# Queries, keys and values of a softmax over heads: stored by chunks, loaded tile by tile, values kept on chip

## The diff under test

Queries and keys are stored chunk by chunk, all three parts in one transfer, as soon as a chunk is split. Nothing is stacked in device memory: the queries of a chunk (2 buffers) and the keys of a tile (3 buffers) are loaded from `part_scratch` by 12 transfers of 8 rows each. The values stay on chip by token, and 4 transfers a turn copy them within the chip into the padded buffer, which is cleared once. ScalarE writes the high part straight from PSUM with the bias added, so the intermediate `full` is gone, and the order of the work of TensorE, VectorE and ScalarE in `project_narrow` goes by chunks. The clearing of `q_stack` and of `k_tile` is gone.

```diff
-def project_narrow(nc, n, wq, wk, wv, bq, bk, bv, q_stack, q_cleared, scratch, k_scratch, v_scratch):
+class HeadTiles:
+    K_BUFS = 3
+    def __init__(self, s):
+        self.q_stack = s.sb("q_stack", [P, 2, PAIRS_H, CW], BF16)
+        self.k_tile = s.sb("k_tile", [P, self.K_BUFS, PAIRS_H, P], BF16)
+        self.v_tok = s.sb("v_by_token", [P, NT, P])
+        self.v_pad = s.sb("v_padded", [P, 2, HEADS, 32])
+        self.q_loaded = [s.sem(f"q_loaded{b}") for b in range(2)]
+        self.k_loaded = [s.sem(f"k_loaded{b}") for b in range(self.K_BUFS)]
+        self.v_cleared = s.sem("v_padded_cleared")
+    def rows(self, scratch, which, t, par):
+        part = scratch[which, TERMS[t][which]]
+        return part.rearrange("(pair par d) x -> par d pair x", par=2, d=HD)[par]
+    def load_queries(self, eng, scratch, c):
+        for t in range(len(TERMS)):
+            for par in range(2):
+                r = 64 * par + HD * t
+                eng.dma_start(self.q_stack[r:r + HD, c % 2],
+                              self.rows(scratch, 0, t, par)[:, :, chunk(c)]).then_inc(self.q_loaded[c % 2], 16)
+    def load_keys(self, eng, scratch, g):
+        b = g % self.K_BUFS
+        for t in range(len(TERMS)):
+            for par in range(2):
+                r = 64 * par + HD * t
+                eng.dma_start(self.k_tile[r:r + HD, b],
+                              self.rows(scratch, 1, t, par)[:, :, tile(g % NT)]).then_inc(self.k_loaded[b], 16)
+def project_narrow(nc, n, wq, wk, wv, bq, bk, bv, tiles, scratch):
...
             @block.tensor
             def _(pe):
-                for i, (w, c) in enumerate(items):
-                    nc.tensor.matmul(acc[:, i], (wq, wk)[w], n[:, chunk(c)], start=True,
+                def project(i):
+                    w, c = items[i]
+                    if i >= 4:
+                        pe.wait_ge(rest_done, i - 3)
+                    nc.tensor.matmul(acc[:, i % 4], (wq, wk)[w], n[:, chunk(c)], start=True,
                                      stop=True).then_inc(projected, 1)
-                for g in range(4):
-                    pe.wait_ge(full_done, g + 1)
+                def project_values(g):
                     for j in range(4):
-                        last = nc.tensor.matmul(acc[:, g, tile(j)], n[:, tile(4 * g + j)], wv, start=True, stop=True)
-                    last.then_inc(projected, 1)
+                        last = nc.tensor.matmul(acc[:, 4 + g, tile(j)], n[:, tile(4 * g + j)], wv, start=True, stop=True)
+                    last.then_inc(v_projected, 1)
+                for i in range(4):
+                    project(i)
+                for g in range(NC):
+                    project_values(g)
+                for i in range(4, len(items)):
+                    project(i)
             @block.vector
             def _(dve):
-                for i, (w, c) in enumerate(items):
-                    dve.wait_ge(projected, i + 1)
-                    nc.vector.tensor_scalar(full[:, w, chunk(c)], acc[:, i], (bq, bk)[w], None,
-                                            ALU.add).then_inc(full_done, 1)
-                for i, (w, c) in enumerate(items):
-                    dve.wait_ge(full_done, i + 1)
+                def less_hi(i):
+                    w, c = items[i]
                     dve.wait_ge(hi_done, i + 1)
-                    nc.vector.tensor_tensor(rest[:, w, chunk(c)], full[:, w, chunk(c)], parts[:, w, 0, chunk(c)],
-                                            ALU.subtract).then_inc(rest_done, 1)
-                for i, (w, c) in enumerate(items):
+                    nc.vector.scalar_tensor_tensor(rest[:, w, chunk(c)], acc[:, i % 4], (bq, bk)[w],
+                                                   parts[:, w, 0, chunk(c)], ALU.add, ALU.subtract).then_inc(rest_done, 1)
+                def less_mid(i):
+                    w, c = items[i]
                     dve.wait_ge(rest_done, i + 1)
                     dve.wait_ge(mid_done, i + 1)
                     nc.vector.tensor_tensor(parts[:, w, 2, chunk(c)], rest[:, w, chunk(c)], parts[:, w, 1, chunk(c)],
                                             ALU.subtract).then_inc(lo_done, 1)
-                dve.wait_ge(v_cleared, 1)
-                for g in range(4):
-                    dve.wait_ge(projected, 8 + g + 1)
-                    for r in range(QUADS):
-                        src = acc[:, g].rearrange("p (t j r d) -> p t j r d", t=4, j=4, r=4)[:, :, :, r]
-                        shift = bv.rearrange("p (j r d) -> p j r d", j=4, r=4)[:, None, :, r].broadcast_to([P, 4, 4, HD])
-                        nc.vector.tensor_tensor(v_pad[:, 4 * g:4 * g + 4, 4 * r:4 * r + 4, HD * r:HD * r + HD], src, shift,
-                                                ALU.add).then_inc(v_read, 1)
+                def values(g):
+                    dve.wait_ge(v_projected, g + 1)
+                    nc.vector.tensor_tensor(tiles.v_tok[:, 4 * g:4 * g + 4], acc[:, 4 + g].rearrange("p (t e) -> p t e", t=4),
+                                            bv[:, None, :].broadcast_to([P, 4, P]), ALU.add).then_inc(v_read, 1)
+                for c in range(NC):
+                    less_hi(2 * c)
+                    less_hi(2 * c + 1)
+                    if c:
+                        values(c - 1)
+                    less_mid(2 * c)
+                    less_mid(2 * c + 1)
+                values(NC - 1)
             @block.gpsimd
             def _(pool):
-                nc.gpsimd.memset(v_pad[:], 0.0).then_inc(v_cleared, 1)
+                nc.gpsimd.memset(tiles.v_pad[:], 0.0).then_inc(tiles.v_cleared, 1)
             @block.scalar
             def _(act):
-                    act.wait_ge(full_done, i + 1)
-                    nc.scalar.activation(parts[:, w, 0, chunk(c)], full[:, w, chunk(c)], ACT.Copy).then_inc(hi_done, 1)
-                for i, (w, c) in enumerate(items):
+                def high(i):
+                    w, c = items[i]
+                    act.wait_ge(projected, i + 1)
+                    nc.scalar.activation(parts[:, w, 0, chunk(c)], acc[:, i % 4], ACT.Identity,
+                                         bias=(bq, bk)[w]).then_inc(hi_done, 1)
+                def middle(i):
+                    w, c = items[i]
                     act.wait_ge(rest_done, i + 1)
                     nc.scalar.activation(parts[:, w, 1, chunk(c)], rest[:, w, chunk(c)], ACT.Copy).then_inc(mid_done, 1)
-                act.wait_ge(q_cleared, 1)
-                for j in range(PARTS):
-                    stack_rows(act, 0, j)
-                act.wait_ge(stacked[0], 2 * len(TERMS) * 16)
+                for i in range(2):
+                    high(i)
+                for c in range(NC):
+                    middle(2 * c)
+                    middle(2 * c + 1)
+                    if c + 1 < NC:
+                        high(2 * c + 2)
+                        high(2 * c + 3)
+                act.wait_ge(stored[0], 32)
+                tiles.load_keys(act, scratch, 0)
             @block.sync
             def _(sp):
-                for j, done in enumerate((hi_done, mid_done, lo_done)):
-                    sp.wait_ge(done, len(items))
+                def store(c):
                     for w in range(2):
-                        sp.dma_start(scratch[w, j], parts[:, w, j]).then_inc(stored[j], 16)
-                    stack_rows(sp, 1, j)
-                sp.wait_ge(v_read, NT)
-                sp.dma_start(v_scratch, v_pad[:].rearrange("p t n e -> p t (n e)")).then_inc(v_stored, 16)
-                sp.wait_ge(v_stored, 16)
-                sp.wait_ge(stacked[1], 2 * len(TERMS) * 16)
-def softmax_over_heads(nc, const, x, att, q_stack, k_scratch, v_scratch, w_out, b_out):
+                        sp.wait_ge(lo_done, 2 * c + w + 1)
+                        sp.dma_start(scratch[w, :, :, chunk(c)].rearrange("j p x -> p j x"),
+                                     parts[:, w, :, chunk(c)]).then_inc(stored[c], 16)
+                store(0)
+                store(1)
+                sp.wait_ge(stored[0], 32)
+                tiles.load_queries(sp, scratch, 0)
+                store(2)
+                store(3)
+                for c in range(1, NC):
+                    sp.wait_ge(stored[c], 32)
...
             def _(sp):
-                def load_keys(g):
-                    b = g % K_BUFS
-                    for par in range(2):
-                        sp.dma_start(k_tile[64 * par:64 * par + KROWS, b].rearrange("r (pair two) k -> r pair two k", two=2)
-                                     [:, :, par], k_scratch[par][:, :, tile(g % NT)]).then_inc(k_loaded[b], 16)
                 def load_values(g):
-                    sp.dma_start(v_pad[:, g % 2].rearrange("p n e -> p (n e)"), v_scratch[:, g % NT])\
-                        .then_inc(v_loaded[g % 2], 16)
-                sp.wait_ge(cleared, 1)
-                for g in range(K_BUFS):
-                    load_keys(g)
-                for g in range(2):
```

(89 more changed lines are left out.)

## The computation

```python
def _L1_attn_a_ref(x, Wq, bq, Wk, bk, Wv, bv, Wo, bo):
    N_HEADS = 16
    B, S, E = x.shape
    H = N_HEADS
    D = E // H
    q = (x @ Wq.T + bq).reshape(B, S, H, D)
    k = (x @ Wk.T + bk).reshape(B, S, H, D)
    v = (x @ Wv.T + bv).reshape(B, S, H, D)
    scores = jnp.einsum('bqnd,bknd->bnqk', q, k) / jnp.sqrt(jnp.float32(D))
    attn = jax.nn.softmax(scores, axis=1)
    out = jnp.einsum('bnqk,bknd->bnqd', attn, v)
    out = out.transpose(0, 2, 1, 3).reshape(B, S, E)
    return out @ Wo.T + bo
```

## The kernel as it stood

| | before |
|---|---|
| time, median of 3 (lowest to highest) | 2880.82 us (2870.83 to 2890.06) |
| the profiled execution's own time | 2873.79 us |
| its span | 2872.0 us |
| PE busy | 2487.2 us (87%) |
| DVE busy | 1993.1 us (69%) |
| ACT busy | 1553.6 us (54%) |
| POOL busy | 1022.5 us (36%) |
| first score of the softmax over heads, in the span | 1357.3 us |
| last score | 2541.1 us |
| DMA packets in the whole span, under 512 bytes | 80186, 58528 |

### One profiled run, no edit

One profiled execution on the slowest core, in us unless ns is written; L12 is line 12 of the kernel. 1 busy time (PEld: TensorE's weight loads), 2 busy tenths in 40 slices (PEclk: granted clock), 3 DMA queues, 4 the chain that ended last, 5 costly groups with the idle time before them and its releaser, 6 DMA issues. The chain is left out here.

```text
span 2872.0 us, 35244 instructions
## 1 busy us (share of the span) xinstructions
PE 2487.2 (87%) x13989; PEld 955.8 (33%) x13989; DVE 1993.1 (69%) x1681; ACT 1553.6 (54%) x1906; POOL 1022.5 (36%) x497
## 2 busy tenths in 40 slices
PE   5989899998999966560899999999999999988597
PEld 3444444444444423330222222222222222224353
DVE  4554655546564435540799999999999999966766
ACT  1334333343333321231888899999888989942101
POOL 1667685766867620020122222222222222211111
PEclk7999999999999987695899999999999999987797
DMA  2011000101001020015011101001111111000000
GB/s 75 16 24 27 20 19 17 24 19 28 15 20 24 8 80 0 0 53 158 16 26 26 26 26 26 22 25 26 26 26 26 26 26 26 24 18 0 1 0 15
DMA packets 80186, 76.43 MB, mean 27 GB/s; under 512 B 58528, under 2 KB 63776, under 8 KB 79264
## 3 DMA queue, kind: packets, MB, share of 16 engines
q1 hardware_dynamic: 79168, 71.16, 9.0%
q10 hardware_dynamic: 864, 3.15, 0.6%
HBM read 48.98 MB, written 11.53 MB: 21 GB/s over the span
## 5 line engine op out<-in xcount | busy, mean ns | idle before, releaser
L812 POOL TENSOR_TENSOR hs_exps<-hs_exps,hs_r_total 128x2048 f32<-128x2048 f32 x64 | 291.5, 4555 | 995.3 <-ACT hs_r_total L965 995.3
L511 ACT ACTIVATE aa_probs<-aa_slot 128x1024 f32<-128x1024 f32 (+1 forms) x320 | 286.3, 895 | 544.7 <-PE aa_slot L442 313.3
L539 POOL TENSOR_TENSOR aa_den<-aa_den,aa_probs 128x1024 f32<-128x1024 f32 (+3 forms) x264 | 526.0, 1992 | 137.7 <-ACT aa_probs L511 112.2
L947 ACT ACTIVATE hs_rounded<-hs_slot 128x1024 bf16<-128x1024 f32 x512 | 493.1, 1057 | 54.5 <-PE hs_slot L865 54.5
L955 ACT ACTIVATE hs_exps<-hs_slot 128x1024 f32<-128x1024 f32 x512 | 473.8, 1039 | 4.5 <-PE hs_slot L865 4.2
L1020 DVE TENSOR_TENSOR hs_exps<-hs_exps,hs_total 128x2048 f32<-128x2048 f32 x192 | 427.7, 2282 | 64.0 <-ACT hs_total L962 64.0
L865 PE MATMUL hs_slot<-l1a_q_stack,hs_k_tile 48*128 48x512 bf16 x2048 | 358.2, 389 | 88.5 <-DMA hs_k_tile<-k_scratch 82.9
L603 DVE TENSOR_REDUCE aa_part_max<-aa_slot 128x2 f32<-128x1024 f32 (+3 forms) x288 | 298.0, 1085 | 100.0 <-PE aa_slot L419 99.8
L857 PE MATMUL hs_slot<-hs_maxima,net_w_neg_ident_bf 128*128 128x512 bf16 x1024 | 296.8, 384 | 36.9 <-DVE hs_maxima L1003 36.9
L455 PE MATMUL aa_acc_y<-aa_probs,aa_values 128*64 128x512 f32 (+3 forms) x1280 | 304.1, 554 | 0.0
L1011 DVE TENSOR_TENSOR hs_part_sums<-hs_exps 128x2048 f32<-128x2048 f32 x128 | 287.1, 2283 | 7.9 <-ACT hs_exps L955 7.9
(11 more groups left out here) (207 smaller groups left out, 2957.4 us busy)
## 6 DMA issues: line engine op xcount, KB each, us to landing
aa_across_swapped<-aa_across SPq DMA_DIRECT2D x128, 128.0 KB, 2.3
hs_v_padded<-v_scratch SPq DMA_DIRECT2D x64, 256.0 KB, 3.0
hs_k_tile<-k_scratch SPq DMA_DIRECT2D x128, 96.0 KB, 3.0
l_w_ff_tw<-in_ff_tw SPq DMA_DIRECT2D x2, 2048.0 KB, 10.1
v_scratch<-ph_values_padded SPq DMA_DIRECT2D x1, 4096.0 KB, 20.7
part_scratch<-ph_parts SPq DMA_DIRECT2D x6, 512.0 KB, 4.0
k_scratch<-part_scratch SPq DMA_DIRECT2D x12, 256.0 KB
l1a_q_stack<-part_scratch ACTq DMA_DIRECT2D x12, 256.0 KB
```

The costliest lines, as they stand in the source:

```text
L511: nc.scalar.activation(probs_of(step[2:])[:, :, a:], sl[:, :, a:], ACT.Exp, scale=1.0 / 8.0).then_inc(act_read, 1)
L539: nc.gpsimd.tensor_tensor(dst, dst, src, ALU.add).then_inc(added, 1)
L812: nc.gpsimd.tensor_tensor(e, e, rtot[:, None, :].broadcast_to([P, 4, CW]), ALU.mult).then_inc(pool_scaled, 1)
L947: nc.scalar.activation(rounded[:, g % 2, places(j)], slot[:, no % SLOTS], ACT.Copy).then_inc(read, 1)
```

## Expected

Transfers alone were taken to bound the gap between the projections and the first score. The terms gave 2880.8 - 68 + 9 + 2 = 2824 us, put at 2820 because issues may be cheaper, range 2800 to 2852.

## Measured

Faster: a run takes 2.6% less time than it did.

| | before | after |
|---|---|---|
| time, median of 4 runs (lowest to highest) | 2883.36 us (2870.83 to 2890.06) | 2805.61 us (2799.18 to 2811.94) |
| ratio, 95% interval | | 0.9735 (0.9691 to 0.9779) |
| span of the profiled execution | 2872.0 us | 2799.2 us |
| first projection to first score | 93.55 us | 29.07 us |
| first score to last score (64 turns) | 1183.84 us | 1184.69 us |

The kernel is 2.65% faster, by 64 to 89 us as the interval has it. In the two traces the stretch between the projections and the first score gives 64.5 us of it, and the loop costs 0.9 us.

A forecast was written before the change was run, and what follows sets the result against it.

The forecast's parts named there:

- queries, keys and values go one after another: Before the first score: twelve query copies, twelve key copies and 4 MB padded values pass through device memory in sequence.
- That transfers bind the gap: Between projections and first score: transfers alone bound the gap, with TensorE idle for 82.9 us.
- The size of the gap's cut: Between projections and first score: the first score moves from 1357.3 to near 1289, removing 68 us.
- The query loads: Before the first score: twelve query copies at up to 0.71 us each, after the first chunk's store, end at 1282.5.
- the landing of the last stores in about 4 us: End of the gap: last stores and their landing of about 4 us, with the change of block, end near 1289.
- That the loop would lose 11 us: Tile loop: two chunk query loads about 4.5 us late each, 9 us in all; second key tile 1 to 2 us.
- The price of 0.71 us: Issue price of the copies into the key scratch, used for query, key and value issues; possibly cheaper.
- That the many small packets fit under the turn of 18.4 us: Tile loop: packets rise from 896 to 2,816 a tile; at 28.5 ns each 5.0 us, which fits.
- The way to a slower kernel: Tile loop: issues and small packets take 21 us a tile, 161 us more, ending at 2974; slower by over 1% 0.11.
- The total: Whole kernel: 2880.8 - 68 + 9 + 2 = 2824 us, put at 2820 as issues may be cheaper.

## Looking back

### Why the prediction was right, and where its terms were off

**The main cause.** The gap between the projections and the first score was bound by transfers, and it shrank from 93.55 to 29.07 us because far less has to move before that score: one chunk of queries (0.8 MB) instead of four (3.1 MB), one key tile instead of 3.1 MB of stacked keys, no 4 MB of values. With all three put back, and only the work by chunks kept and the clearing of the key buffer left out, it was 87.5 us again; 3.4 of the remaining 6.1 us are the wait for that clearing. The queries are the largest part, 32 to 46 us: put back alone they made it 75.0 us, as 3.1 MB into groups of 8 partitions moved at 56 GB/s. With the keys alone put back it was 48.3 us, with the values alone 39.6.

**That transfers bind the gap: right.** TensorE worked the same 10.68 us in it before and after. The forecast had queries, keys and values go one after another, and that was not so: the trace before has the twelve query copies issued over 51.9 us on ScalarE's queue, beside the key copies on SyncE's:

```profile
1276.53 51.90 ACTq L672 DMA_DIRECT2D l1a_q_stack<-part_scratch  x12
```

Accordingly the three cost 75.7 us in all when put back one at a time, and 58.4 together.

**The size of the gap's cut, forecast 68 us: 64.5 measured.** The forecast put the first score 25.3 us after the first projection; it was 29.1. The query loads, forecast to be issued by 18.8 us after the first projection at up to 0.71 us each, were issued by 13.6 at 0.42 us each (5.07 us for 12). The step that failed is the next one, the landing of the last stores in about 4 us: one took 12.9 us, issued behind the loads of the first queries, and SyncE waited 10.8 us for it. From the last query issue to the first score it was 15.5 us instead of 6.5. The 4 us were the median of the six stores in the kernel before, and there too a store behind narrow copies took far longer, as this line from 1281 to 1304.3 us shows:

```profile
part_scratch<-ph_parts SPq DMA_DIRECT2D x1, 512.0 KB, 23.4
```

**That the loop would lose 11 us, 9 where a chunk of queries is loaded in it (twice) and 2 for the second key tile: mis-sized, 0.9 us in all.** From the first to the last score the loop took 1184.69 us instead of 1183.84. Twelve key issues take 4.30 us, four value issues 2.65. The timeline at a change of chunk:

```profile
1621.82 2.65 SPq L864 DMA_DIRECT2D l1a_v_padded<-l1a_v_by_token  x4
1624.51 4.35 SPq L659 DMA_DIRECT2D l1a_q_stack<-part_scratch  x12
...
1628.96 5.37 SPq L667 DMA_DIRECT2D l1a_k_tile<-part_scratch  x12
...
1640.27 3.61 SPq L864 DMA_DIRECT2D l1a_v_padded<-l1a_v_by_token  x4
```

The three groups are issued within 12.5 us (1621.8 to 1634.3), not 20, and the next values come 18.45 us after the last: this turn was not late. The price of 0.71 us had been taken from copies of 256 KB; a transfer of 16 KB took 0.36 us.

**That the many small packets fit under the turn of 18.4 us: right, by more than forecast.** Forecast 5.0 us of engine time a turn; in two turns (37 us) the packets took 10.5% of the engines' time, 1.9 us a turn. The way to a slower kernel, 21 us a turn, stayed far off: with 16 issues the turn is 18.46 us.

**The total: forecast 2820 us, measured 2805.6.** The sum had 57 us of gain. In the traces 64.5 - 0.9 = 63.6 come from where the change acts, 10 us more than forecast in the loop and 3.5 us less in the gap, so the two misses partly cancel. The other 9.2 us between the two spans come from code that did not change: 5.7 us more ahead of the first projection and 14.9 us less after the last score. Nearly all of the latter goes with TensorE's granted clock: in the windows it is busy 251.37 us at a mean of 0.82 of full speed before and 236.65 us at 0.87 after, for the same instructions. The kernels of the experiments, with that same code, took 313.5 to 331.1 us there at 0.88 to 0.82, with no visible relation to what was put back (values alone 316.8, keys alone 331.0). The medians of four runs each are 77.8 us apart, so some 14 us of the gain lie outside the two stretches. The prediction had no term for them, no experiment ties them to an edit, and whether the change has a part in them stays open.

### What to carry to other kernels

When a stage waits for transfers alone, count what must land before its first instruction, and send only that ahead; the rest can follow under the work. Here the 24 copies that stacked all data in advance became some 800 small ones inside a loop that had the time: 16 issues in an 18.4 us turn cost nothing. Price an issue and a packet by transfers of the same size and destination: the price from large copies was twice too high here (0.71 against 0.36 us), and a rate of 129 to 168 GB/s, taken while two kinds of copy ran, was two to three times too high for one of them alone (56). And count what a transfer stands behind: the store that took 12.9 us instead of 4 was issued after loads that kept half of the engines busy.

### What the runs showed of the hardware

- Copies of 8 rows by 8 runs keep about half of the DMA engines busy: 53.7% when whole queries went on chip, 44.0% when keys went from device memory to device memory, while stores from all 128 partitions reach nine tenths in the slices. By the Trainium skill, "DMA: Bandwidth & Descriptors", section "Why a DMA increments its semaphore by 16 and not by 1", a transfer uses the largest number of engines up to 16 that divides the slowest dimension of both sides, which is 8 for these. The shares agree with 8 of 16.
- The same 3.1 MB in the same 12 pieces took 56 us into groups of 8 partitions (56 GB/s) and 18.3 us into device memory (172 GB/s). The Trainium skill, "SBUF — State Buffer", section "Door 1: The DMA port swizzle", says that the bandwidth depends on how many of the 16 ports the partitions reach; 8 neighbouring partitions reach two, and from its 435 GB/s for all 16 an estimate for two is 54 GB/s. The measured 56 GB/s is near it, but the estimate is no ceiling here: loads of a quarter of the size into the same groups moved at 67 GB/s when the first chunk's went alone and at 97 GB/s when 36 were issued in a row. No run here changed the partitions alone.
- Packets of 32 bytes within the chip are cheap: in two turns of the loop after (1700 to 1737 us) the trace's packets of 32 bytes took 8 ns each on average, and those of 256 bytes from device memory 17 ns.
